# Products that nobody reads, issued on TensorE in the waits ahead of six stages of a four-layer gated cross-attention kernel

## The edit

`rehearse(n)` issues n products of the identity with three blocks (384 columns) of the weight tile into bank 0, each a group of its own that nobody waits for or reads. It is called ahead of the turn, and between the turn and the wait for `XT`, in the first three attentions, the routed layer and the third and fourth feed-forward part. The turn of the third feed-forward part is split into two calls. The drain ahead of the third attention also waits until bank 0 has been emptied. Nothing that is computed for the output changes.

```diff
+            def rehearse(n):
+                for _ in range(n):
+                    nc.tensor.matmul(bank[0][:, 0:3 * P], ident, W[:, 0:3 * P], start=True, stop=True)
...
                     if a == 1:
                         values(1, 0, NC, ra, s_fa)
+                    rehearse((1, 4, 3)[a])
                     turn(XN, 0, TPB)
+                    rehearse((2, 1, 1)[a])
                     pe.wait_ge(s_ea, ra.n)
                     first_queries(a, 0, 2, rk, s_fk)
...
             pe.wait_ge(s_ld[2], 16)
+            rehearse(5)
             turn(XN)
+            rehearse(2)
             pe.wait_ge(s_ea, ra.n)
             for c in range(NC):
                 product(ra, [(w("wr1"), XT[:, half(c)])], s_fa)
...
                 if c == 1:
-                    r6.drain(pe, (2, 3, 6, 7))
+                    r6.drain(pe, (0, 2, 3, 6, 7))
                     first_keys(2, 0, 2)
...
             attention(2)
-            turn(XN)
+            rehearse(5)
+            turn(XN, 0, 4)
+            rehearse(6)
+            turn(XN, 4, NT)
+            rehearse(2)
             pe.wait_ge(s_ea, ra.n)
             pe.wait_ge(s_win, 1)
...
             pe.wait_ge(s_ld[4], 16)
+            rehearse(14)
             turn(XN)
+            rehearse(2)
             pe.wait_ge(s_ea, ra.n)
             bk = rb.fill(pe)
```

## The computation

```python
x = x + jnp.tanh(g_xattn[0]) * _L0_xattn_ref(_layernorm(x), ctx, ctx, ...)   # 16 heads of 8
x = x + jnp.tanh(g_ffn[0])   * _L0_ffn_ref(_layernorm(x), weight, bias)      # fp8 quantized product
x = x + jnp.tanh(g_xattn[1]) * _L1_xattn_ref(_layernorm(x), ctx, ctx, ...)
x = x + jnp.tanh(g_ffn[1])   * _L1_ffn_ref(_layernorm(x), ...)   # routed layer, 8 experts + shared, 2 rounds
x = x + jnp.tanh(g_xattn[2]) * _L2_xattn_ref(_layernorm(x), ctx, ctx, ...)
x = x + jnp.tanh(g_ffn[2])   * _L2_ffn_ref(_layernorm(x), w_gate, w_up, w_down)
x = x + jnp.tanh(g_xattn[3]) * _L3_xattn_ref(ctx, _layernorm(x), ...)        # 8 heads of 64
x = x + jnp.tanh(g_ffn[3])   * _L3_ffn_ref(_layernorm(x), w_gate, c_fc, c_proj)  # top 2 of 8 experts
```

## Where the time went without the edit

| | before |
|---|---|
| time, median of 3 (lowest to highest) | 810.71 us (810.64 to 810.85) |
| time of the profiled execution | 810.27 us |
| its span, first to last instruction | 808.5 us |
| mean granted TensorE clock (1 is full speed) | 0.938 |
| PE busy | 718.2 us (89%), 5042 products |
| DVE busy | 550.9 us (68%) |
| ACT busy | 497.0 us (61%) |
| POOL busy | 170.3 us (21%) |

### Its profile

One profiled execution on the slowest core, in us unless ns is written; L12 is line 12 of the kernel. 1 busy time (PEld: TensorE's weight loads), 2 busy tenths in 40 slices (PEclk: granted clock), 3 DMA queues, 4 the chain that ended last, 5 costly groups with the idle time before them and its releaser, 6 DMA issues. The chain is left out here.

```text
span 808.5 us, 15028 instructions
## 1 busy us (share of the span) xinstructions
PE 718.2 (89%) x5042; PEld 401.9 (50%) x5042; DVE 550.9 (68%) x1749; ACT 497.0 (61%) x1343; POOL 170.3 (21%) x161
## 2 busy tenths in 40 slices
PE   5988996899998788999689999798989999779887
PEld 3666773566664322333256666453346666544222
DVE  8799978599984478487757999844066655436543
ACT  4788863588883667697658889326665655322101
POOL 7412300641102166256542000201000000000000
PEclk9999998799998869998879999889999999969999
DMA  5793000570000000000007100000000000000000
GB/s 204 149 306 146 2 2 1 109 181 6 2 2 1 0 0 1 1 0 1 0 5 156 19 2 2 27 1 0 0 1 2 1 1 1 1 1 0 2 0 26
DMA packets 17356, 27.59 MB, mean 34 GB/s; under 512 B 1408, under 2 KB 15360, under 8 KB 16640
## 3 DMA queue, kind: packets, MB, share of 16 engines
q1 hardware_dynamic: 17280, 26.64, 12.2%
HBM read 19.03 MB, written 7.60 MB: 33 GB/s over the span
## 5 line engine op out<-in xcount | busy, mean ns | idle before, releaser
L899 ACT ACTIVATE RING<-RING,NMX 128x256 f32<-128x256 f32 x384 | 190.9, 500 | 36.6 <-DVE NMX L1851 36.5
L1851 DVE CUSTOM_DVE_ANT_0 RING<-bank,ADJM 128x256 f32<-128x256 f32 x384 | 144.0, 414 | 19.2 <-PE bank L1270 12.7
L1317 PE MATMUL bank<-W,RING 128*128 128x128 f32 x768 | 117.3, 278 | 14.1 <-ACT RING L911 12.7
L1317 PEld LDWEIGHTS bank<-W,RING 128*128 128x128 f32 x768 | 88.1, 142 | 35.7 <-ACT RING L899 26.6
L1863 DVE COPY RING<-bank 128x512 f32<-128x512 f32 x144 | 98.6, 686 | 7.7 <-PE bank L1317 7.2
L559 POOL TENSOR_TENSOR small<-small 128x2 f32<-128x2 f32 (+2 forms) x16 | 19.0, 1188 | 347.8 <-DVE small L1723 347.8
L899 ACT ACTIVATION_READ_ACCUMULATOR RING<-RING,NMX 128x1 f32 x384 | 72.7, 189 | 0.0
L814 ACT ACTIVATE RING<-bank,NMX 128x512 f32<-128x512 f32 x64 | 43.4, 683 | 42.0 <-PE bank L1204 21.3
L1469 PE MATMUL bank<-ARENA,W 64*128 64x512 f32 x180 | 62.4, 709 | 3.5 <-DVE ARENA L2067 2.2
L1791 DVE TENSOR_REDUCE NMX<-bank 128x1 f32<-128x512 f32 x64 | 39.4, 678 | 31.9 <-PE bank L1171 31.9
L1335 PE MATMUL bank<-RING,ARENA 128*32 128x256 f32 x768 | 60.8, 390 | 0.2
(11 more groups left out here) (268 smaller groups left out, 1316.1 us busy)
## 6 DMA issues: line engine op xcount, KB each, us to landing
scratch<-ARENA SPq DMA_DIRECT2D x18, 192.0 KB, 2.7
ARENA<-scratch SPq DMA_DIRECT2D x6, 576.0 KB, 8.3
W<-in_weights SPq DMA_DIRECT2D x1, 2564.0 KB, 22.9
scratch<-ARENA SPq DMA_DIRECT2D x18, 128.0 KB, 2.8
ARENA<-scratch SPq DMA_DIRECT2D x6, 384.0 KB, 6.3
W<-in_weights SPq DMA_DIRECT2D x2, 1024.0 KB, 14.2
W<-in_weights SPq DMA_DIRECT2D x1, 1905.5 KB, 15.4
scratch<-ARENA SPq DMA_DIRECT2D x18, 64.0 KB, 7.9
```

Source lines behind the costliest of these rows:

```text
L899: nc.scalar.activation(P_OF(n)[:, q * S:(q + 1) * S], S_OF(n)[:, q, :], ACT.Exp, bias=NMX[:, 2 * t + q:2 * t + q + 1], scale=-1.0, accum_o ...
L1317: mm = nc.tensor.transpose(bk[:, o:o + P], P_OF(n)[:, i:i + P], ident)
L1851: nc.vector.tensor_tensor_reduce(out=S_OF(n)[:, q, :], in0=SBANK(n)[:, q * S:(q + 1) * S], in1=ADJM[:, b, q, :], scale=-1.0, scalar=BIG, o ...
```

## A guess before measuring

PE at its lower clock was taken to bound the stage openings. Last part 5.3, third 3.2, routed layer 2.5 and half of the attentions' 10.6 made 16.3 us; less some 2, about 14, so 796.5 us, range 789 to 804.

## Timing with the edit

The kernel needs nearly the same time, 0.41% less.

The change took 808.44 us (median of 20 runs, 801.97 to 815.2) against 810.63 us before (20 runs on the same chips): a ratio of 0.9959 with a 95% interval of 0.994 to 0.9977. It is faster, by about 3.3 us; 14 us were forecast.

The account below looks back on a forecast made before the run.

Parts of the forecast that it names:

- one product of 384 columns takes about 0.33 us: Price of each new product at full clock, estimated from eight 512-column products in 3.70 us, about 0.44 each.
- the fills fit into the waits: All places: fourteen products fill 4.7 of 5.45 us, forty-eight about 16 of some 19 us, so they add little.
- some 2 us: Deducted from 16.3 us for places where the fill ends after the data came or the clock still sags.
- the openings ran at half clock and that filling the waits would lift them: Openings after layer-norm waits: PE ran at 0.50 to 0.57 granted clock; its work in those waits keeps the clock up.
- only about half of an attention's faster opening is kept: Attentions: second and third up to 4.8 us each, first about 1; half of 10.6 counted, the rest lost to waits.
- the 11 us that were forecast for the three parts: Gains at full clock: last part 5.3 us, third part 3.2 with the turn, routed layer 2.5.
- The rival of the prediction: Clock falls anyway; products take 0.67 us each, 32 us in 19 us of waits: about 815 us; chance of slower 0.04.

## Looking back

### Why the prediction was wrong

**Main cause: each new product costs twice what it was priced at.** The prediction said that one product of 384 columns takes about 0.33 us, so that fourteen fill 4.7 of the last part's 5.45 us of waiting and all forty-eight take 16 us of some 19. The trace after shows 3.46 us for five and 9.30 us for fourteen at full clock, 0.69 and 0.66 us each, and 33.5 us for all forty-eight, far more than the waits that were counted. The error was in how a row was read. "x8, 3.70 us" of 512 columns was taken for eight products; a float32 product leaves two records, so it was four, at 0.93 us each. (Eight into 3.70 us would also have been 0.46 us and not the 0.44 that was used, a small slip beside the factor of two.) So the step that failed is that the fills fit into the waits, and the mis-sized term of the sum is the "some 2 us" set aside for fills that end late. From the end of the attention ahead to the first useful product the third part took 10.09 instead of 7.66 us, the last part 12.00 instead of 8.32 us. With 22 products instead of 48, counted to fit the waits at 0.69 us each, the routed layer and the third and last part together took 43.4 us, with the 48 of the change 49.6 us, before 51.8 us: 8.5 us of gain against 2.3 us. The difference, 6.2 us, is the largest part of the some 11 us by which the forecast gain was missed. The whole kernel with the 22 took 0.9908 of the time before (interval 0.9867 to 0.9949), the change 0.9959 (0.994 to 0.9977). With fitted products in these three parts alone the parts again took 43.4 us, but the whole took 0.9946 (0.9915 to 0.9976), where the counts of the change in the same parts alone took 0.9974 (0.994 to 1.0008): the whole times point the same way, and do not separate this pair.

**That the openings ran at half clock and that filling the waits would lift them was right.** The routed layer's opening went from 0.50 to 1.00, those of the second and third attention from 0.57 to 1.00. The 24 records of the third part took 10.46 instead of 13.41 us, the eight of the last part 3.68 instead of 6.26 us, both as forecast (10.7 and 3.70).

**That only about half of an attention's faster opening is kept was about right for the second attention.** 4.8 us at most were counted for one, and half of it. With products in the attentions alone the second attention was 2.76 us shorter in an execution without half-speed stretches in its loop, the third 1.27 us, and the kernel took 0.9963 of the time before (0.9934 to 0.9992), some 3 us. 5.3 us had been counted for the three together, which that interval just reaches. In the trace of the change the first attention ended 6.0 us later, and from there to the first queries of the second it took 2.5 us more; with the same products and none elsewhere these were 1.8 and 0.4 us. Half-speed stretches in that loop also come with code that is untouched (the end at 123.73 and 121.62 us in two kernels without products there, at 121.25 before), so how much of this the fills bring stays open.

**Not foreseen: 1.6 us come back among the experts.** In the four kernels with 128 by 128 products ahead of the last part, whose opening then runs at full clock, the time from its first 64-column product to the end of PE's work is 83.1 to 83.2 us; in the two with none there it is 81.6 us. PE waits there for DVE again and again. Behind one of these waits two products of 512 columns (four records) take this in the kernel after, at a granted clock of 0.56:

```profile
770.53 0.50 PE L1090 MATMUL bank<-ARENA,W 24*128 24x512 bf16 x1 [0.94 <-DVE ARENA L2298]
770.96 3.52 PE L1681 MATMUL bank<-ARENA,W 128*128 128x512 f32 x4
```

and this before, 1.53 us less, at 1.00:

```profile
768.05 0.38 PE L1090 MATMUL bank<-ARENA,W 24*128 24x512 bf16 x1 [0.93 <-DVE ARENA L2283]
768.36 1.99 PE L1666 MATMUL bank<-ARENA,W 128*128 128x512 f32 x4
```

The wait is the same in both. Behind the next such wait both kernels are slow (3.39 us after, 3.60 us before). Why the clock falls behind the first only in the one was not tried.

**The sum as measured.** Three parts -2.3 us and experts +1.6 us by the traces, attentions about -3.0 us by the kernel with products in them alone: -3.7 us, and -3.3 us were measured. The agreement is partly luck, as the -3.0 us carry an interval of -0.6 to -5.4 us. Of the 11 us that were forecast for the three parts, before the 2 us set aside, 8.7 did not come: 6.2 us were the length of the fills; of the other 2.5 a wait of 1.39 us for DVE in the third part, which appears once PE is early, is the largest piece that the trace names.

**The rival of the prediction**, that the clock falls all the same and the fills then cost double, did not happen with this change: the openings are at 1.00. But the 0.67 us that it gave a product at half clock is what one takes at full clock, so the 32 us of fills that it feared came true with the clock up (33.5 us). The fall itself is what products of one row and one column brought about: 1.0371 of the time before, with the fourteen fills of the last part in 15.94 us instead of 9.30.

### What to carry to other kernels

A fill has a price as soon as it is longer than the wait. Count it so that it ends when the data come, by the duration of one such product in the trace (and see how many records one product leaves), and look whether the operation behind it still shows its wait; where it shows none, the fill is on the path. The fill has to work the array, not only to occupy PE (with products of one row and one column the kernel took 1.0371 of the time before), and the gain has to be looked for behind the next point where PE waits for another engine.

### What the runs showed of the hardware

- A float32 product of 384 columns with a weight of 128 by 128 took 0.69 us at full clock and left two records; one with a weight of 1 row and 1 column took as long at full clock (1.45 us for two, as against 1.46 us), and 1.35 us at half (two in 2.71 us). The turn of a 128 by 128 tile left one record.
- The granted clock stayed at 0.50 through 22 us in which PE was busy without a gap, with products of one row and one column for most of it. It also fell in stretches of the attention loops where PE was busy 11.93 of 12 us (0.72). In the kernel with 22 products it was 1.00 from 146 to 150 us and 0.58 from 150 to 158 us, and PE's longest wait from 142 us on was 0.57 us.
- Such falls in the loops come in some executions and not in others of the same code (a kernel whose first attention is untouched had 0.72 from 32 to 44 us, the kernel before 1.00 from 33 to 45 us), and they go with the time: the execution times of the change ran from 801.97 us at a mean clock of 0.972 to 815.2 us at 0.951. The Trainium skill, page "TensorE: Matmul & The Clock Gate", section "What's actually happening", says that the activity is watched in a free-running way, so that the same kernel meets it differently from run to run. That would fit; no run here shows it.
